# Moving dense steps around the four Gram chunks of each batch tile in a recommendation-model kernel

## The chip, the cores and the metric

One core of one Trainium2 chip runs the whole program. The metric is device time in microseconds (us) of that core, from launch to the last result; lower is better. TensorE runs its own instruction order, written out by hand; ScalarE and VectorE follow it, GpSimd issues the row gathers, and SyncE issues the other transfers.

## What is computed

A batch of 2048 samples. For each sample, 26 rows of 128 numbers are looked up in 26 tables (1,000 to 125,000 rows each), and a dense row of 128 numbers stands beside them as the 27th. All 351 dot products between different rows of one sample, followed by the dense row, go through three layers:

```python
e = jnp.stack([tbl_0[ids[:, 0]], ..., tbl_25[ids[:, 25]]], axis=1)
combined = jnp.concatenate([e, r_dense_x[:, None, :]], axis=1)
z = jnp.einsum('bfd,bgd->bfg', combined, combined)[:, TRIU_I, TRIU_J]
h = jnp.concatenate([z.reshape(B, -1), r_dense_x], axis=1)
h = jnp.maximum(h @ W_top1 + b_top1, 0.0)      # 479 -> 512
h = jnp.maximum(h @ W_top2 + b_top2, 0.0)      # 512 -> 256
y = h @ W_top3                                 # 256 -> 1
```

## The kernel before

The 2048 samples are 16 tiles of 128 (`TILES`), four tiles to a batch (`BT`, four batches). The step list of a tile comes from `tile_steps(t)` (L81); TensorE runs the lists of tiles 0 to 15 in order (L528), and ScalarE walks the same lists for its copies (L656). Below, b is the tile's batch and u its place in it (0 to 3). The steps are:

- **T (t, c)**, `transpose_fill` (L399): seventeen of the tables are looked up by indirect gathers into `gat`, which has two buffers (even and odd tiles). TensorE transposes the gathered columns in five fills of 4, 4, 4, 4 and 1 columns into two PSUM buffers, and ScalarE copies each into `ct` (`copy_fill`, L595). In batch 0 the last fill also holds two extra columns. The gathers of tile t+2 may begin only when the five fills of tile t are transposed (`gather`, L361): the last T of a tile starts 17 gathers on GpSimd (19 for tiles 1 to 3).
- **O (b, m)**, a field, `onehot_products` (L410): nine tables of 1,000 rows are looked up as products with a one-hot matrix. VectorE builds it in eight pieces in an eight-slot ring (`build_chunk`, L695); TensorE runs sixteen 512-column matmuls, and ScalarE copies the product (L571). In batches 1 to 3 a field serves the following batch's four tiles: fields 0 and 1 of batch b+1 run in tile u = 0, fields 2 and 3 in u = 1, 4 and 5 in u = 2, and 6 to 8 in u = 3.
- **G (t, c)**, a Gram chunk, `gram_chunk` (L443): each tile's Gram products come in four chunks of 32 matmuls with 27 columns; one such fp32 matmul stands in the profile as two records, so a chunk is 64 records and a tile 256. ScalarE copies chunks 0 and 2, VectorE 1 and 3 (`copy_gram`).
- **P**, `place_columns` (L581): ScalarE copies the field products of the next tile into `ct`.
- **Z (t-1)**, `turn_pairs` (L483): the pairs of the tile before, picked by VectorE (`pick_pairs`, L717) after its four Gram chunks, are transposed.
- **L (job, n, m)**, a layer block (`layer_block`, L494): four blocks of layer 1, two of layer 2, one of layer 3, for the 512 samples of the batch before (J0 to J6 below). The last batch runs as two tiles together, then one (`E`), then one more as the tail (L547).

`ahead_of(t)` (L149) says how many pieces of the next tile's first field VectorE builds after each Gram chunk.

So a tile of the later batches with u = 1 runs T0, T1, J2, T2, O2, T3, J3, T4, Z, O3, then G0, P, G1, G2, G3. Before the change a step stands between G1 and G2 in tiles 0, 2, 6, 10, 12, 13 and 14 only. Between T4 and G0, tiles 3, 7 and 11 have two fields (and J6 from tile 7 on), tiles 4 and 8 have O1 and J1, tiles 5 and 9 have Z and O3, and tiles 1, 2, 6 and 10 have nothing.

Of the kernel before, what the change touches and what calls it, by code (L numbers as in the profile page):

```python
# [80 lines left out]
def tile_steps(t):  # L81
# [13 lines left out]

    J = L(b - 1) if b else []
# [6 lines left out]
    if t == TILES - 1:  # L103
        return T[0:1] + N[4:5] + T[1:2] + N[5:6] + T[2:3] + Z + T[3:4] + N[6:7] + E[0:4] + T[4:5] + G + E[4:7]
    if last and u == 0:
        return T[0:2] + J[0:0] + T[2:4] + Z + T[4:5] + J[0:2] + G[0:1] + PL + G[1:2] + J[2:3] + G[2:4]
# [37 lines left out]
def onehots_of(t):  # L144

    return [s for s in tile_steps(t) if s[0] == "O" and s[1] > 0]
# [18 lines left out]
def build(nc, dense_t, ids, ids_t, w1, b1, w2, b2, w3, out, tables):  # L165
    with ExitStack() as ctx:
# [83 lines left out]
        def fill_columns(c):  # L250
            return range(c * TCH, min((c + 1) * TCH, NG))

        def extra(t, c):

            return NX if t < BT and c == TF - 1 else 0
# [4 lines left out]
        def gathers_landed(t, c):  # L260

            return sum(len(fill_columns(c)) + extra(i, c) for i in range(t % GS, t + 1, GS))
# [97 lines left out]
        def _(pool):  # L360
            def gather(t):  # L361
# [8 lines left out]
                for c in range(TF):  # L370
                    for i in fill_columns(c):
# [4 lines left out]
                if t < BT:  # L376
                    for e, f in enumerate(ONEHOT[NA:]):
# [3 lines left out]
                        ).then_inc(gathered[t % GS][TF - 1], 16)  # L381
# [16 lines left out]
        def _(pe):  # L398
            def transpose_fill(t, c):  # L399
                cols = fill_columns(c)  # L400
# [9 lines left out]
            def onehot_products(b, m):  # L410
# [16 lines left out]
                if n > 0:  # L427
# [380 lines left out]
```

## Time and profile before

| | |
|---|---|
| median of 3 runs | 675.27 us (670.31 to 675.47) |
| the profiled execution, its own time | 664.23 us |
| its span, first to last instruction | 662.4 us |
| TensorE busy with matmuls | 389.8 us (59%) |
| GpSimd busy (gathers) | 270.1 us (41%) |
| VectorE busy | 233.8 us (35%) |
| ScalarE busy | 185.9 us (28%) |
| mean granted TensorE clock | 0.771 of full speed |

Engine names in the profile: PE is TensorE's matmul, PEld its weight load, DVE VectorE, ACT ScalarE, POOL GpSimd. Idle time before an instruction is shown with what released it; "issue" means that the engine waited for nothing that the profile shows. A granted clock of 1.00 is 2.4 GHz, 0.50 is 1.2 GHz.

### The profile page before, as it was taken

What the parts mean: (1) busy time and instruction counts of PE and PEld (TensorE: products, weight loads), DVE (VectorE), ACT (ScalarE), POOL (GpSimd) and SP (SyncE); (2) the same over time, 40 slices, a digit from 0 to 9 for tenths busy, and PEclk for the clock granted to TensorE, in tenths of its full rate; (3) what the DMA queues carried; (4) which work ended last, traced back from release to release, by engine and by line L of the source; (5) the groups of instructions that cost most, each with busy time, mean ns of one, the idle gap of its engine ahead of it and who ended that gap; (6) DMA issues with size and microseconds to landing.
All of it is one profiled execution on the core that took longest, in us unless ns stands there. A gap on an engine that the chain in (4) does not pass through costs nothing.

```text
span 662.4 us, 12018 instructions
## 1 busy us (share of the span) xinstructions
PE 389.8 (59%) x5327; PEld 277.8 (42%) x5327; DVE 233.8 (35%) x389; ACT 185.9 (28%) x281; POOL 270.1 (41%) x288
## 2 busy tenths in 40 slices
PE   6744548253582847728278294663729545563986
PEld 4533436142371625425156271442417432331675
DVE  7724726052290805216057170521607310010211
ACT  6522314122040503213113130321403231231652
POOL 7772731716335071441705417044260727245000
PEclk9975859577596977958579587795858868695999
DMA  8930312212122120211203112121220101011000
GB/s 223 267 87 19 84 41 42 52 23 69 26 56 62 31 59 25 67 38 27 66 9 82 37 38 53 23 70 37 49 52 1 49 21 48 21 30 40 4 3 2
DMA packets 24196, 33.61 MB, mean 51 GB/s; under 512 B 6528, under 2 KB 17539, under 8 KB 24145
## 3 DMA queue, kind: packets, MB, share of 16 engines
q0 software_dynamic: 8960, 18.37, 11.0%
q1 hardware_dynamic: 15184, 14.48, 9.3%
q8 instruction: 42, 0.69, 0.4%
q14 instruction: 10, 0.07, 0.0%
HBM read 32.82 MB, written 0.01 MB: 50 GB/s over the span
## 4 chain that ended last, share of the span: by engine, by line
PE 44%; issue 29%; ACT 3%; DVE 2%; ACTq 0%; DVEq 0%
PE gram L460 13%; PE prod L431 7%; PE prod L433 6%; PE back L502 5%; PE back L506 3%; PE front L405 3%; PE back L492 2%; ACT ct L600 2%; PE prod L502 1%; DVE ring L708 1%; PE prod L506 1%; PE back L487 1%; ACT h L625 1%; DVE z L722 1%; PE prod L492 0%
## 5 line engine op out<-in xcount | busy, mean ns | idle before, releaser
L372 POOL DMA_INDIRECT gat<-in_tbl,idx x272 | 260.5, 958 | 333.8 <-PE front L405 169.0
L460 PE MATMUL gram<-ct 128*32 128x27 f32 x4096 | 102.4, 214 | 219.1 <-issue 214.5
L460 PEld LDWEIGHTS gram<-ct 128*32 128x32 f32 x4096 | 76.4, 131 | 252.1 <-issue 246.1
L708 DVE TENSOR_SCALAR ring<-idb,rowid 125x516 fp32r<-125x516 int32 x216 | 146.7, 743 | 22.7 <-PE prod L433 21.9
L715 DVE COPY z<-gram 128x216 f32<-128x216 f32 x32 | 12.2, 382 | 357.5 <-PE gram L460 333.8
L431 PE MATMUL prod<-ring,tab_hi 125*128 125x512 f32 x264 | 116.2, 440 | 30.0 <-ACT oh L579 17.0
L433 PE MATMUL prod<-ring,tab_lo 125*128 125x512 f32 x264 | 111.8, 423 | 0.8 <-issue 0.8
L600 ACT COPY ct<-front 128x512 f32<-128x512 f32 (+2 forms) x80 | 72.6, 963 | 21.9 <-PE front L405 16.5
L431 PEld LDWEIGHTS prod<-ring,tab_hi 125*128 125x128 f32 x264 | 55.2, 209 | 47.9 <-issue 34.1
L607 ACT COPY z<-gram 128x216 f32<-128x216 f32 x32 | 11.2, 350 | 213.4 <-remote 115.2
L433 PEld LDWEIGHTS prod<-ring,tab_lo 125*128 125x128 f32 x264 | 55.0, 208 | 12.6 <-issue 1.4
L405 PE MATMUL front<-ident,gat 128*128 128x128 f32 x272 | 44.1, 291 | 5.3 <-ACT ct L600 3.7
L405 PEld LDWEIGHTS front<-ident,gat 128*128 128x128 f32 x272 | 33.6, 149 | 14.9 <-issue 12.5
L579 ACT COPY oh_last<-prod 128x512 f32<-128x512 f32 x14 | 8.2, 586 | 96.7 <-PE prod L433 81.0
L502 PE MATMUL back<-zt,w1z 117*128 117x512 f32 (+2 forms) x84 | 32.8, 526 | 0.0
L579 ACT COPY oh<-prod 128x512 f32<-128x512 f32 x20 | 11.7, 586 | 70.0 <-PE prod L433 45.1
L722 DVE STREAM_TRANSPOSE z<-z 128x864 f32<-128x864 f32 x16 | 30.4, 1902 | 0.8
L589 ACT COPY ct<-oh 128x768 f32<-128x768 f32 x16 | 24.8, 1550 | 0.0
L506 PE MATMUL back<-h,w2s 128*128 128x512 f32 (+2 forms) x56 | 22.2, 537 | 1.5 <-issue 1.5
L502 PEld LDWEIGHTS back<-zt,w1z 117*128 117x128 f32 x84 | 15.6, 195 | 15.8 <-issue 15.5
L702 DVE TENSOR_SCALAR ring<-h,rowid 125x512 fp32r<-125x512 f32 x40 | 17.1, 483 | 4.2 <-remote 1.6
L691 DVE TENSOR_TENSOR tab_lo<-gram,tab_hi 125x512 fp32r<-125x512 f32 x18 | 11.6, 685 | 16.0 <-ACT gram L569 11.7
(73 smaller groups left out, 219.8 us busy)
## 6 DMA issues: line engine op xcount, KB each, us to landing
idb<-in_ids_t SPq DMA_DIRECT2D x27, 258.0 KB
gat<-in_tbl,idx POOLq DMA_INDIRECT x272
oh<-in_tbl SPq DMA_DIRECT2D x3, 448.0 KB
oh<-in_dense_t SPq DMA_DIRECT2D x4, 256.0 KB
gat<-in_tbl SPq DMA_DIRECT2D x2, 448.0 KB
h<-in_tbl SPq DMA_DIRECT2D x2, 448.0 KB
w1z<-in_w SPq DMA_DIRECT2D x1, 702.0 KB
w2s<-in_w SPq DMA_DIRECT2D x1, 512.0 KB
```

The source lines that it names most:

```text
L372: nc.gpsimd.indirect_dma_start(out=gat[:, t % GS, i, :], out_offset=None, in_=tables[GATHERED[i]][:, :], in_offset=bass.IndirectOffsetOnAx ...
L405: ins = nc.tensor.transpose(front[:, (TF * t + c) % 2, n, :], gat[:, t % GS, col, :], ident[:, :])
L431: nc.tensor.matmul(prod[:, :], tab_hi[0:OH_P, m, k, :], ring[0:OH_P, k, 0:SB], start=(k == 0), stop=False)
L433: nc.tensor.matmul(prod[:, :], tab_lo[0:OH_P, m, k, :], ring[0:OH_P, k, 0:SB], start=False, stop=(k == OH_K - 1)).then_inc(used, 1)
L460: ins = nc.tensor.matmul(gram_bank(n)[QUAD * j:QUAD * (j + 1), i, :], one, one[:, 0:NF], start=True, stop=True)
L502: ins = nc.tensor.matmul(dst, w1z[0:ZP, k, units], zt[0:ZP, k, lo:hi], start=False, stop=(k == ZK - 1))
L506: ins = nc.tensor.matmul(dst, w2s[:, k, units], h1[:, k, lo:hi], start=(k == 0), stop=(k == M1 - 1))
L579: nc.scalar.copy(products_home(b, m), prod[:, :]).then_inc(prod_free, 1)
L589: nc.scalar.copy(ct[:, t % 2, :, :, NG + NS:NF].rearrange("p g j e -> p e j g"), src)
L600: nc.scalar.copy(ct[:, t % 2, :, :, cols.start:cols.start + n].rearrange("p g j f -> p f j g"), src).then_inc(front_free, 1)
L708: nc.vector.tensor_scalar(ring[0:OH_P, k, :], idb[0:OH_P, n % IDB, :, 0:IW], rowid[0:OH_P, k:k + 1], None, ALU.is_equal).then_inc(built, 1)
L722: nc.vector.transpose(z2[:, :, 0:QUAD], z1[:, :, :].rearrange("p g f -> p f g")).then_inc(z1_turned, 1)
```

## The change

It rearranges the lists of tiles 1 to 11 and 15, and three smaller things. For tiles 1 to 11 a field or layer block stands between G1 and G2 and one ahead of G0; for tiles 1, 2 and 3 that is one field cut in half (step H): its first eight matmuls ahead of G0, the other eight between G1 and G2. In tiles with u = 3 the place step P moves behind G2. Tile by tile, the steps that change their place:

- tile 1: O3 leaves its place ahead of T4; its halves go ahead of G0 and between G1 and G2
- tile 2: O5, whole between G1 and G2 before, is cut into halves the same way
- tile 3: O7 moves from behind T4 to ahead of it; O8, ahead of G0 before, is cut into halves
- tiles 4 and 8: J1 moves from ahead of G0 to between G1 and G2
- tiles 5 and 9: J3 moves from ahead of T4 to ahead of G0; O3 moves from ahead of G0 to between G1 and G2
- tiles 6 and 10: O4 moves from ahead of T4 to behind it
- tiles 7 and 11: O8 moves from ahead of G0 to between G1 and G2
- tile 15: block E3 moves from ahead of T4 to behind it

Batch 0 gathers and transposes its short fill (one column and the two extra ones) first instead of last. VectorE's building ahead becomes six pieces after G1 for every tile but tile 0. In the tail, layer 2 runs by input block, and each block waits for its own piece of layer 1 instead of for all four.

```diff
     if t == TILES - 1:
-        return T[0:1] + N[4:5] + T[1:2] + N[5:6] + T[2:3] + Z + T[3:4] + N[6:7] + E[0:4] + T[4:5] + G + E[4:7]
+        return T[0:1] + N[4:5] + T[1:2] + N[5:6] + T[2:3] + Z + T[3:4] + N[6:7] + E[0:3] + T[4:5] + E[3:4] + G + E[4:7]
...
     if u == 0:
-        return T[0:2] + O[0:1] + T[2:3] + Z + T[3:4] + J[0:1] + T[4:5] + O[1:2] + J[1:2] + G[0:1] + PL + G[1:4]
+        return T[0:2] + O[0:1] + T[2:3] + Z + T[3:4] + J[0:1] + T[4:5] + O[1:2] + G[0:1] + PL + G[1:2] + J[1:2] + G[2:4]
     if u == 1 and b == 0:
-        return T[0:2] + O[2:3] + T[2:3] + Z + T[3:4] + O[3:4] + T[4:5] + G[0:1] + PL + G[1:4]
+        return T[0:2] + O[2:3] + T[2:3] + Z + T[3:5] + halves(3, 0) + G[0:1] + PL + G[1:2] + halves(3, 1) + G[2:4]
     if u == 1:
-        return T[0:2] + J[2:3] + T[2:3] + O[2:3] + T[3:4] + J[3:4] + T[4:5] + Z + O[3:4] + G[0:1] + PL + G[1:4]
+        return T[0:2] + J[2:3] + T[2:3] + O[2:3] + T[3:5] + J[3:4] + Z + G[0:1] + PL + G[1:2] + O[3:4] + G[2:4]
+    if u == 2 and b == 0:
+        return T[0:4] + Z + O[4:5] + T[4:5] + halves(5, 0) + G[0:1] + PL + G[1:2] + halves(5, 1) + G[2:4]
     if u == 2:
-        return T[0:2] + J[4:5] + T[2:4] + Z + O[4:5] + T[4:5] + G[0:1] + PL + G[1:2] + O[5:6] + G[2:4]
-    return T[0:2] + J[5:6] + T[2:3] + O[6:7] + T[3:4] + Z + T[4:5] + O[7:8] + J[6:7] + O[8:9] + G[0:1] + PL + G[1:4]
+        return T[0:2] + J[4:5] + T[2:4] + Z + T[4:5] + O[4:5] + G[0:1] + PL + G[1:2] + O[5:6] + G[2:4]
+    if b == 0:
+        return T[0:3] + O[6:7] + T[3:4] + Z + O[7:8] + T[4:5] + halves(8, 0) + G[0:2] + halves(8, 1) + G[2:3] + PL + G[3:4]
+    return T[0:2] + J[5:6] + T[2:3] + O[6:7] + T[3:4] + Z + T[4:5] + O[7:8] + J[6:7] + G[0:2] + O[8:9] + G[2:3] + PL + G[3:4]
...
 def ahead_of(t):
-    if t + 1 == TILES or not onehots_of(t + 1):
-        return 0, 0, 0, 0
-    steps = [s for s in tile_steps(t) if s[0] in "GO"]
-    return (0, 6, 0, 0) if steps[-3][0] == "O" else (2, 1, 2, 1)
+    return (2, 1, 2, 1) if t == 0 else (0, 6, 0, 0) if t + 1 < TILES and onehots_of(t + 1) else (0, 0, 0, 0)
...
+        def fill_columns(t, c):
+            part = (c + TF - 1) % TF if t < BT else c
+            return range(part * TCH, min((part + 1) * TCH, NG))
...
-            for i, (_, n, m) in enumerate(TAIL):
-                if n > 1:
-                    pe.wait_ge(tail_free, M1 if n == 2 else M1 + M2)
-                layer_block(tail_banks[i], TAIL_JOB, n, m).then_inc(tail_done, 1)
+            for m in range(M1):
+                layer_block(tail_banks[m], TAIL_JOB, 1, m).then_inc(tail_done, 1)
+            for k in range(M1):
+                pe.wait_ge(tail_free, k + 1)
+                for m in range(M2):
+                    ins = nc.tensor.matmul(tail_banks[M1 + m][:, 0:P], w2s[:, k, m * P:(m + 1) * P], h1[:, k, lo:hi],
+                                           start=(k == 0), stop=(k == M1 - 1))
+                    if k == M1 - 1:
+                        ins.then_inc(tail_done, 1)
+            for k in range(M2):
+                pe.wait_ge(tail_free, M1 + k + 1)
+                ins = nc.tensor.matmul(tail_banks[M1 + M2][0:1, 0:P], w3s[:, k:k + 1], h2[:, k, lo:hi],
+                                       start=(k == 0), stop=(k == M2 - 1))
+            ins.then_inc(tail_done, 1)
```

## Rows read from the trace of the kernel before

**Rows 1.** The page: shares of the chain that ended last, then the gathers' group

```profile
PE 44%; issue 29%; ACT 3%; DVE 2%; ACTq 0%; DVEq 0%
PE gram L460 13%; PE prod L431 7%; PE prod L433 6%; PE back L502 5%; PE back L506 3%; PE front L405 3%; PE back L492 2%; ACT ct L600 2%; PE prod L502 1%; DVE ring L708 1%; PE prod L506 1%; PE back L487 1%; ACT h L625 1%; DVE z L722 1%; PE prod L492 0%
L372 POOL DMA_INDIRECT gat<-in_tbl,idx x272 | 260.5, 958 | 333.8 <-PE front L405 169.0 <-issue 95.9 <-PE front L407 68.9
```

**Rows 2.** Timeline of POOL, tile 7: first and last gather; start us, duration us

```profile
353.36 0.95 POOL L372 DMA_INDIRECT gat<-in_tbl,idx  x1 [21.02 <-PE front L405]
...
373.38 0.95 POOL L372 DMA_INDIRECT gat<-in_tbl,idx  x1 [0.30 <-issue]
```

**Rows 3.** Timeline of PE, tile 7: J6, then Gram matmuls

```profile
356.28 0.62 PE L511 MATMUL back<-h,w3s 128*1 128x128 f32 x16
360.94 0.37 PE L460 MATMUL gram<-ct 128*32 128x27 f32 x19
...
377.33 2.15 PE L460 MATMUL gram<-ct 128*32 128x27 f32 x141 [0.50 <-issue]
381.13 1.28 PE L460 MATMUL gram<-ct 128*32 128x27 f32 x76 [1.64 <-issue]
```

**Rows 4.** Busy time by stretch, Gram alone: gather stretches of tiles 6, 7

```profile
311.40:333.70 22.30, 5.44 (x101) 3.48 (x102) 0.61 0.25 63
353.40:375.60 22.20, 2.69 (x36) 1.95 (x37) 0.74 0.31 75
```

**Rows 5.** Timeline of PE, tile 2 into 3: O5, G2 and G3, then O6

```profile
175.51 0.80 PE L431 MATMUL prod<-ring,tab_hi 125*128 125x512 f32 x1
...
179.89 0.39 PE L431 MATMUL prod<-ring,tab_hi 125*128 125x512 f32 x1
...
181.38 1.31 PE L460 MATMUL gram<-ct 128*32 128x27 f32 x128
...
184.90 0.48 PE L431 MATMUL prod<-ring,tab_hi 125*128 125x512 f32 x1
...
188.69 0.60 PE L405 MATMUL front<-ident,gat 128*128 128x128 f32 x4
```

**Rows 6.** Stretches from last landing to G3, tiles 1, 3, 4, 5, 7, 8, 9, 11

```profile
sum 40.60, PE 26.41; mean PE 3.30
```

**Rows 7.** The same for tiles 2, 6, 10, 12, 13; length, PE busy, PEclk, DMA, GB/s

```profile
173.90:182.70 8.80, 7.61 (x154) 0.66 0.00 0
333.70:343.10 9.40, 8.14 (x172) 0.65 0.01 2
496.50:503.70 7.20, 6.39 (x144) 0.71 0.00 0
...
sum 42.90, PE 37.43; mean PE 7.49
```

**Rows 8.** The same from G3 to the next tile's T4: tiles 5, 7, 3

```profile
299.20:310.60 11.40, 11.40 (x44) 0.85 0.13 25
382.40:394.00 11.60, 10.77 (x46) 0.90 0.13 28
...
218.70:229.20 10.50, 9.74 (x45) 1.00 0.14 27
```

**Rows 9.** The chain in order of time, tile 5: block J3; start us, us

```profile
266.61 0.86 PE back L492 x2
267.47 2.59 PE back L502 x6
```

**Rows 10.** Timeline, tile 15's Gram and the tail

```profile
644.22 1.35 PE L460 MATMUL gram<-ct 128*32 128x27 f32 x133 [0.61 <-ACT ct L600]
...
657.48 2.05 PE L506 MATMUL gram<-h,w2s 128*128 128x128 f32 x16 [0.46 <-ACT h L625]
...
659.99 0.60 PE L511 MATMUL front<-h,w3s 128*1 128x128 f32 x4 [0.46 <-ACT h L625]
```

**Rows 11.** DMA queues between 376 and 384 us: packets, MB, share

```profile
q8 instruction: 2, 0.03, 2.0%
```

More of the change, by code:

```diff
@@ L94, in L, with halves @@
         return [("L", job, 1, m) for m in range(M1)] + [("L", job, 2, m) for m in range(M2)] + [("L", job, 3, 0)]
+    def halves(m, h):
+        return [("H", b + 1, m, h)]
     J = L(b - 1) if b else []
@@ L144, in onehots_of @@
 def onehots_of(t):
-    return [s for s in tile_steps(t) if s[0] == "O" and s[1] > 0]
+    return [s[:3] for s in tile_steps(t) if (s[0] == "O" and s[1] > 0) or (s[0] == "H" and s[3] == 0)]
 def ahead_of(t):
-    if t + 1 == TILES or not onehots_of(t + 1):
-        return 0, 0, 0, 0
-    steps = [s for s in tile_steps(t) if s[0] in "GO"]
-    return (0, 6, 0, 0) if steps[-3][0] == "O" else (2, 1, 2, 1)
+    return (2, 1, 2, 1) if t == 0 else (0, 6, 0, 0) if t + 1 < TILES and onehots_of(t + 1) else (0, 0, 0, 0)
 def order_of(b, m):
@@ L248, in build @@
         y_out = sem("y_out")
-        def fill_columns(c):
-            return range(c * TCH, min((c + 1) * TCH, NG))
+        def fill_columns(t, c):
+            part = (c + TF - 1) % TF if t < BT else c
+            return range(part * TCH, min((part + 1) * TCH, NG))
         def extra(t, c):
-            return NX if t < BT and c == TF - 1 else 0
+            return NX if t < BT and c == 0 else 0
         def extra_rows(t, e):
@@ L260, in gathers_landed @@
         def gathers_landed(t, c):
-            return sum(len(fill_columns(c)) + extra(i, c) for i in range(t % GS, t + 1, GS))
+            return sum(len(fill_columns(i, c)) + extra(i, c) for i in range(t % GS, t + 1, GS))
         def raw_table(m):
@@ L370, in gather @@
                 for c in range(TF):
-                    for i in fill_columns(c):
+                    for i in fill_columns(t, c):
                         nc.gpsimd.indirect_dma_start(
@@ L375, in gather @@
                         ).then_inc(gathered[t % GS][c], 16)
-                if t < BT:
-                    for e, f in enumerate(ONEHOT[NA:]):
+                    for e, f in enumerate(ONEHOT[NA:NA + extra(t, c)]):
                         nc.gpsimd.indirect_dma_start(
@@ L380, in gather @@
                             in_offset=bass.IndirectOffsetOnAxis(ap=idx[:, t, NG + e:NG + e + 1], axis=0),
[L381 removed]
+                        ).then_inc(gathered[t % GS][c], 16)
             nc.gpsimd.iota(rowid_i[:, :], pattern=[[1, OH_K]], base=0, channel_multiplier=OH_K).then_inc(rowid_made, 1)
@@ L399, in transpose_fill @@
             def transpose_fill(t, c):
-                cols = fill_columns(c)
+                cols = fill_columns(t, c)
                 pe.wait_ge(gathered[t % GS][c], 16 * gathers_landed(t, c))
@@ L408, in transpose_fill, with onehot_products @@
                 ins.then_inc(transposed, 1)
-            def onehot_products(b, m):
+            def onehot_products(b, m, chunks=range(OH_K)):
                 n = order_of(b, m)
@@ L426, in onehot_products @@
                     pe.wait_ge(lo_ready, m + 1)
-                if n > 0:
+                if n > 0 and chunks[0] == 0:
                     pe.wait_ge(prod_free, n)
-                for k in range(OH_K):
+                for k in chunks:
                     pe.wait_ge(built, OH_K * n + k + 1)
@@ L535, in _ @@
                         onehot_products(*q)
+                    elif kind == "H":
+                        b, m, h = q
+                        onehot_products(b, m, range(h * OH_K // 2, (h + 1) * OH_K // 2))
                     elif kind == "G":
@@ L596, in copy_fill @@
                 act.wait_ge(transposed, TF * t + c + 1)
-                cols = fill_columns(c)
+                cols = fill_columns(t, c)
                 n = len(cols) + extra(t, c)
@@ L670, in _ @@
                                 copy_halves(m)
+                    elif kind == "H" and q[2] == 1:
+                        copy_products(*q[:2])
                     elif kind == "P":
```

3 lines of the change are left out of this document (2 added, 1 removed).

## The prediction

> **What bounds the kernel now.** I read the page's chain first. 44% of the span is TensorE and 29% "issue", and the gathers' group shows POOL idle for 169.0 us before gathers because it waited for transposes (L405), with 68.9 us more behind L407, the two extra columns of the same step [rows 1]. So POOL waits for TensorE, and TensorE has gaps that nothing explains by a wait.
>
> The timeline of one tile, POOL beside PE, shows the pattern. In tile 7 the seventeen gathers for tile 9 run from 353.36 to 374.33 [rows 2], one every 1.25 us, and nothing can hurry them. In the same time a Gram chunk crawls: 36 of tile 7's 256 records start between 353.4 and 375.6, against 101 in tile 6, where nothing stands ahead of G0 [rows 4]. At 377.33, some 3 us after the last gather ended, 141 records start in 2.15 us [rows 3]. Dense matmuls don't crawl: O7, J6 and O8 lie between T4 (just ahead of 353.36) and the first Gram record at 360.94, with J6 at 356.28 [rows 3], about 8 us for two fields and a small block, their plain price below. I take this as it stands: during gathers Gram is slow and dense work is not, and why is open.
>
> So a tile is a loop of about 40 us: **a gather stretch** of some 22 us that has a fixed length, in which up to 8 us of dense work is free, and **a back stretch** from the last landing to the next T4, which is all on the path. In no tile does Gram pass G1 before the gathers end: with nothing ahead, tile 6 reaches record 101 of the 128 of G0 and G1 [rows 4]. The step between G1 and G2 (I call it the middle step) is therefore paid for in the back stretch, and a step ahead of G0 is free. I cut the back stretch at G3. From the last landing (the cut is 1.2 to 2.8 us behind the end of the last gather) to G3, the eight tiles without a middle step take 40.6 us together, 5.1 each [rows 6]; the five with one take 42.9 us, 8.6 each, from 7.2 (tile 10) to 9.4 (tile 6) [rows 7].
>
> **The change, part by part.** Prices first. A field at full clock takes 188.69 - 184.90 = 3.79 us; O5 of tile 2, straight behind G1, takes 181.38 - 175.51 = 5.87 us, since its first matmuls run at half clock until about 179.9 [rows 5]. A layer block takes 0.86 + 2.59 = 3.45 us [rows 9].
>
> *Middle steps.* After the change tiles 4 to 11 all have a whole one and tiles 1 to 3 half a field. Whole: 8 x 8.58 = 68.6 us. Half: 8.58 less half of 5.87, so 5.65, times 3 is 16.9. Together 85.5 us. Before, tiles 1 to 11 took 40.6 + 8.8 + 9.4 + 7.2 = 66.0 us [rows 6, 7]. **+19.5 us.** The bounds are tile 10's and tile 6's lengths for all of them: 11 x (7.2 - 8.58) = -15 and 11 x (9.4 - 8.58) = +9.
>
> *Units moved into or out of the gather stretch.* O3 of tile 1, and O4 of tiles 6 and 10, leave the part ahead of T4: -3 x 3.79. J3 of tiles 5 and 9: -2 x 3.45. O7 of tile 3 goes in: +3.79. Together **-14.5 us** [rows 5, 9]. What they move into is free because the gathers run 21 us whatever TensorE does [rows 2]; the most that stands there afterwards is O7 and J6 in tile 7, less than today. Without that cover they would cost all of it again, +14.5. The units that leave the gather stretch for the middle (O8, J1, O3 of tiles 5 and 9) are already paid for in the line above.
>
> *The clock behind G3.* Tiles without a middle step come out of the Gram burst still at half clock: tile 5's 11.4 us behind G3 have 0.85 of full clock, tile 7's 11.6 have 0.90, tile 3's 1.00 [rows 8]. Clock 0.85 is 30% of the time at half, 3.4 us; 0.90 is 2.3 us; half of that is lost, 1.7 and 1.2. The other tiles without one lie nearer to tile 3; I take **-3.6 us** in all, between 0 and twice that.
>
> *The stall in the burst.* In tile 7 PE stops for 1.64 us in the middle of the Gram burst, at 381.13 [rows 3]; four more tiles without a middle step have such a stop, none of the five with one has: G2 and G3 together run in 1.31 us behind O5 [rows 5]. Between 376 and 384 us the instruction queue moves two packets [rows 11], so I read it as a wait for instructions. It is inside the lengths above and is not counted again. The Trainium skill (Runtime: NRT & Kernel Launch, "Instruction fetch mechanics") says that crossing from one 16 KiB block of instructions to the next is mostly hidden. The row shows one that is not; by the page the five stops would have another cause, and if that cause followed G2 and G3 behind the middle step, they would come back at up to 5 x 1.64 = 8.2 us, which would make the change a loss.
>
> *The end.* Tile 15's G0 waits for ScalarE's copy of T4 (idle 0.61 us before it [rows 10]; the weight load's share a little more); with E3 between, that wait is covered: -0.7. In the tail layer 2 starts 0.46 us late, and layer 3 waits 0.46 us for both halves [rows 10]; by blocks the first three quarters of layer 2 and half of layer 3 run under these waits: -0.7. Together **-1.4 us**, from -0.6 (one of the two hidden anyway) to -2.
>
> *Edits at nothing.* The short fill first in batch 0 leaves the same 19 gathers and the same transposes; they land a whole tile before they are read, and no wait of T0 for a gather shows. The two extra gathers only change their place on POOL. It costs if POOL is late: T4 now has four columns, some 0.2 us, for three tiles. J3 behind T4 ends later, and SP's load of the next batch's dense rows waits for it, with the id rows of later fields queued behind; they have more than a tile to spare. P behind G2 in tiles 3, 7 and 11 runs on ScalarE under the next tile's first field, or ahead of its copies in tile 12, where the 10 us to T4 are copies: up to +1. Six pieces built behind G1 instead of spread: VectorE builds them while TensorE runs the middle step, and the pairs come after; up to 1.3 us in tile 1 alone, where Z follows four fills. Half a field in `prod` blocks nothing: no other step uses that bank in batch 0.
>
> **The sum.** 19.5 - 14.5 - 3.6 - 1.4 = 0.0 us against the profiled execution's own 664.23 us. That is 11 us below the median of the runs shown, 675.27, and below the lowest of them, so the runs differ by more than the parts of this sum. Put on the median, the forecast is 675.3 us.
>
> **The rivals.**
>
> *No gain, no loss* (the forecast): what leaves the path ahead of T4 comes back behind G1. For it: every tile with a middle step pays it in full [rows 7]. Chance 0.43 for within 1%, about what a measurement of this kernel can tell from no change.
>
> *Faster, by the clock.* If dense work straight behind G1 brings the full clock back as soon as in tile 10 (7.2 us to G3), each middle step costs 1.4 us less, -15 us: 660 us. For it: tile 10's row; against it: tiles 2 and 6 took 8.8 and 9.4 [rows 7]. It decides where full clock returns less than about 2 us after the middle step begins. The Trainium skill (TensorE: Matmul & The Clock Gate, "Why this matters for your kernels") advises against idle gaps between bursts of matmuls, since they throttle the engine; O5's matmuls, slow then fast [rows 5], agree with it. Chance 0.25.
>
> *Faster, by the gather stretch.* If with less ahead of it G0 and G1 get done before the gathers end, the middle step is free too: eight whole ones at 3.5 us, -28 us, 647 us. Against it: tile 6 with nothing ahead doesn't get there [rows 4], and no tile after the change has less ahead. Chance 0.05.
>
> *Slower.* The middle step runs at half clock as long as in tile 6, 9.4 us to G3, and what follows gains nothing: +9 + 3.6, 688 us. It decides where the clock returns 4 us or later after the step begins, as in tile 2 [rows 5]. Chance 0.2.
>
> *Slower, by the stops.* If the five stops of the Gram burst come back at full length behind the middle step, +8.2 us, 683 us; against it: none of the five tiles with a middle step has one, for it: the instruction packets are the same [rows 5, 11]. Chance 0.04, and 0.03 for the smaller waits above (VectorE late for the pairs, ScalarE late by P) with one of these.
>
> **How the numbers follow.** Faster by over 1% 0.30, within 1% 0.43, slower by over 1% 0.27. The range takes both bounds of the middle step with the clock's: 675.3 - 14 to 675.3 + 12, that is 661 to 687; cut off are the free middle steps and the far end of the slower cases. The likeliest case alone lies between 669 and 682.
>
> **What would show it.** In the new profile: from the last landing to G3 about 8.6 us in every tile from 4 to 11, and a middle step that starts after the last gather has ended (right), or under it (the second faster case). A middle field near 3.8 us means the clock case, near 5.9 the slower one. Gram records in the gather stretches between the 36 of tile 7 and the 101 of tile 6 today [rows 4]. No stop of over a microsecond in G2 and G3. T4 of tiles 6 and 10 one field earlier behind G3. The prediction is wrong if the gather stretch changes its length, or if dense work ahead of G0 is slower than 3.8 us a field.

## The result, and the profile after

The changed kernel takes 682.41 us in the median of 18 runs (671.58 to 690.07); the kernel before, beside it, 671.25 us in as many (665.37 to 679.64). The ratio is 1.0106, 95% interval 1.0056 to 1.0157: **slower by about 1%, some 7 us** (the medians differ by 11; the ratio leaves disturbed runs out). The forecast was no change within 1%. The time lies in the range of 661 to 687 us. The ratio lies just beyond the 1%, and its interval reaches to both sides of it, so the runs don't tell the case that had a chance of 0.43 from a small version of the one that had 0.27. The forecast's 675.3 us stood on the median of three runs, 4 us above the 671.25 that before has in eighteen; by chance that brought it 4 us nearer to the time measured. The profiled execution of after took 683.06 us, close to its median; that of before, 664.23 us, was quicker than all eighteen runs. Of the 18.8 us between the two spans (681.2 against 662.4), a part is therefore chance.

From the page of the kernel after, the chain's shares by engine, then the groups of the gathers and of the Gram matmuls (busy, mean ns of one, idle time before them and what ended it):

```profile
PE 55%; issue 36%; ACT 5%; DVE 2%; another core or an unknown queue 2%; DMA 0%; SPq 0%; DVEq 0%; ACTq 0%
L382 POOL DMA_INDIRECT gat<-in_tbl,idx x272 | 259.4, 954 | 346.5 <-PE front L414 244.6
L469 PE MATMUL gram<-ct 128*32 128x27 f32 x4096 | 102.1, 205 | 224.0 <-issue 223.9
```

The picture is that of [rows 1]: GpSimd waits for TensorE's transposes, now 346.5 us in all, and TensorE has gaps ahead of Gram matmuls that no wait explains, 224 us. The gathers themselves are unchanged (259.4 us against 260.5).

The stretches from the last landing to G3, cut as in [rows 6, 7], for all of tiles 1 to 11 of the kernel after (tiles 1, 2, 6, 7 and 10 shown). Columns: length, then busy time of PE, PEld, DVE, ACT and POOL, then PEclk, DMA share, GB/s:

```profile
133.30:141.20 7.90, 6.05 (x169) 4.67 (x169) 4.33 (x7) 1.61 (x4) 0.00 (x0) 0.56 0.01 2
172.00:179.40 7.40, 6.07 (x174) 4.64 (x174) 4.35 (x8) 3.17 (x5) 0.00 (x0) 0.61 0.01 2
...
333.80:344.00 10.20, 8.88 (x197) 7.08 (x197) 4.89 (x7) 3.61 (x5) 0.00 (x0) 0.62 0.01 2
376.50:386.20 9.70, 8.03 (x219) 6.58 (x219) 4.64 (x8) 1.51 (x4) 0.00 (x0) 0.69 0.02 4
...
500.80:511.20 10.40, 8.81 (x201) 7.15 (x202) 4.88 (x7) 3.61 (x5) 0.00 (x0) 0.61 0.01 2
...
sum 99.30, PE 83.64 PEld 62.65 DVE 45.72 ACT 31.04 POOL 0.00; mean PE 7.60 PEld 5.70 DVE 4.16 ACT 2.82 POOL 0.00
...
220.60:230.80 10.20, 9.37 (x43) 6.49 (x44) 9.49 (x15) 6.89 (x8) 0.00 (x0) 1.00 0.14 28
...
304.30:310.50 6.20, 5.91 (x29) 3.55 (x27) 4.25 (x7) 3.64 (x5) 0.00 (x0) 1.00 0.11 14
...
386.20:396.30 10.10, 9.25 (x43) 6.46 (x44) 9.48 (x15) 6.87 (x8) 0.00 (x0) 1.00 0.10 27
...
sum 99.80, PE 92.64 PEld 66.07 DVE 86.80 ACT 54.38 POOL 0.00; mean PE 7.72 PEld 5.51 DVE 7.23 ACT 4.53 POOL 0.00
```

Below the first sum stand the stretches from G3 to the next T4 (tiles 3, 5 and 7 of the twelve from tile 0 to 11), which answer to [rows 8].

- From the last landing to G3, tiles 1 to 11 take 99.3 us; before they took 66.0 [rows 6, 7]. **That is +33.3 us; the forecast had +19.5.** The eight whole middle steps sit in stretches of 76.8 us together, 9.6 each (priced at 8.58); the three halves in 22.5, 7.5 each (priced at 5.65).
- From G3 to the next T4 the sum is 99.8 us, and 117.3 in the same twelve stretches of before. **That is -17.5 us; the forecast had -14.5 - 3.6 = -18.1.** The granted clock is now 1.00 in all of them but the last (0.80), also in those of tiles 5 and 7, which had 0.85 and 0.90 in [rows 8].

The two make +15.8 us where the forecast had +1.4. Behind tile 12 nothing was changed but E3 and the tail. Yet the end, from tile 14's T4 to the last matmul, took 43.8 us against 38.8 in this execution of after, which had half clock for some 10 us of the tail. Five of the experiments below end in the same way; four of them took 37.4 to 37.5 us for that part, the fifth 38.0.

The timeline of PE in the kernel after shows where the middle steps lose: tile 2's half field, then tile 6's whole field, the first matmul of tile 10's, and two rows of the tail. Columns: start us, us, engine, line, operation, and idle time ahead:

```profile
174.51 0.80 PE L440 MATMUL prod<-ring,tab_hi 125*128 125x512 f32 x1
175.10 0.63 PE L442 MATMUL prod<-ring,tab_lo 125*128 125x512 f32 x1
...
177.66 0.44 PE L442 MATMUL prod<-ring,tab_lo 125*128 125x512 f32 x1
178.03 1.31 PE L469 MATMUL gram<-ct 128*32 128x27 f32 x128
...
335.62 0.90 PE L469 MATMUL gram<-ct 128*32 128x27 f32 x49 [0.50 <-issue]
336.45 0.80 PE L440 MATMUL prod<-ring,tab_hi 125*128 125x512 f32 x1
...
341.31 0.53 PE L442 MATMUL prod<-ring,tab_lo 125*128 125x512 f32 x1
341.68 0.39 PE L440 MATMUL prod<-ring,tab_hi 125*128 125x512 f32 x1
...
342.70 1.31 PE L469 MATMUL gram<-ct 128*32 128x27 f32 x128
...
503.55 0.80 PE L440 MATMUL prod<-ring,tab_hi 125*128 125x512 f32 x1
...
671.83 2.93 PE L511 MATMUL front<-zt,w1z 117*128 117x128 f32 x12 [0.57 <-ACT zt L638]
...
676.64 1.95 PE L570 MATMUL gram<-h,w2s 128*128 128x128 f32 x16
```

The whole field starts at 336.45 and its full clock comes back only at about 341.3, nearly 5 us later. It lasts 342.70 - 336.45 = 6.25 us, where a field at full clock takes 3.79 [rows 5]. The half field is nearly over when full clock comes back: 3.52 us for eight matmuls. G2 and G3 follow without a stop in all tiles from 1 to 11, in 1.31 us (1.51 in tile 1).

The Gram matmuls alone, in the gather stretches of tiles 6 and 7 of the kernel after (length, PE busy, PEclk, DMA share, GB/s), answer to [rows 4]:

```profile
311.60:333.80 22.20, 4.34 (x76) 0.64 0.27 66
354.30:376.50 22.20, 4.21 (x54) 0.68 0.31 75
```

### The profile page after: what moved, and what is told of

It reads as the page before. It is cut to its first block, busy times and chain, and to the rows that moved or that the text cites. A ratio compares the mean times of both kernels' runs of the same rounds, so it can differ in the third digit from the quotient of the medians.

```text
span 681.2 us, 12019 instructions
## 1 busy us (share of the span) xinstructions
PE 405.7 (60%) x5327; PEld 285.9 (42%) x5327; DVE 234.7 (34%) x389; ACT 186.3 (27%) x281; POOL 269.6 (40%) x288
## 4 chain that ended last, share of the span: by engine, by line
PE 55%; issue 36%; ACT 5%; DVE 2%; another core or an unknown queue 2%; DMA 0%; SPq 0%; DVEq 0%; ACTq 0%
PE gram L469 15%; PE prod L440 11%; PE prod L442 10%; PE back L511 5%; PE front L414 3%; PE back L515 3%; PE back L501 2%; ACT ct L623 2%; PE prod L515 1%; PE prod L511 1%; DVE ring L727 1%; ACT h L648 1%; DVE z L747 1%; PE back L496 1%
## 5 line engine op out<-in xcount | busy, mean ns | idle before, releaser
L382 POOL DMA_INDIRECT gat<-in_tbl,idx x272 | 259.4, 954 | 346.5 <-PE front L414 244.6
L469 PEld LDWEIGHTS gram<-ct 128*32 128x32 f32 x4096 | 74.0, 120 | 261.3 <-issue 260.2
L733 DVE TENSOR_SCALAR ring<-idb,rowid 125x516 fp32r<-125x516 int32 x216 | 146.6, 743 | 27.7 <-PE prod L442 26.6
L440 PE MATMUL prod<-ring,tab_hi 125*128 125x512 f32 x264 | 121.6, 461 | 28.8 <-issue 12.0
L442 PE MATMUL prod<-ring,tab_lo 125*128 125x512 f32 x264 | 116.2, 440 | 0.0
L440 PEld LDWEIGHTS prod<-ring,tab_hi 125*128 125x128 f32 x264 | 58.3, 221 | 45.7 <-issue 30.6
L623 ACT COPY ct<-front 128x512 f32<-128x512 f32 (+2 forms) x80 | 72.7, 969 | 15.6 <-PE front L414 7.7
L442 PEld LDWEIGHTS prod<-ring,tab_lo 125*128 125x128 f32 x264 | 58.2, 220 | 12.4
L414 PE MATMUL front<-ident,gat 128*128 128x128 f32 x272 | 42.6, 283 | 5.7 <-ACT ct L623 5.7
L414 PEld LDWEIGHTS front<-ident,gat 128*128 128x128 f32 x272 | 32.2, 143 | 15.0 <-issue 12.5
L511 PE MATMUL back<-zt,w1z 117*128 117x512 f32 (+2 forms) x84 | 35.6, 564 | 0.0
L511 PEld LDWEIGHTS back<-zt,w1z 117*128 117x128 f32 x84 | 17.7, 220 | 18.8 <-issue 18.1
L727 DVE TENSOR_SCALAR ring<-h,rowid 125x512 fp32r<-125x512 f32 x40 | 17.5, 487 | 7.2 <-remote 4.5
L501 PE MATMUL back<-oh,w1d 128*128 128x512 f32 (+2 forms) x28 | 17.3, 706 | 3.1 <-ACT zt L638 2.4
```

Of the source, the lines that this page charges most:

```text
L382: nc.gpsimd.indirect_dma_start(out=gat[:, t % GS, i, :], out_offset=None, in_=tables[GATHERED[i]][:, :], in_offset=bass.IndirectOffsetOnAx ...
L414: ins = nc.tensor.transpose(front[:, (TF * t + c) % 2, n, :], gat[:, t % GS, col, :], ident[:, :])
L440: nc.tensor.matmul(prod[:, :], tab_hi[0:OH_P, m, k, :], ring[0:OH_P, k, 0:SB], start=(k == 0), stop=False)
L442: nc.tensor.matmul(prod[:, :], tab_lo[0:OH_P, m, k, :], ring[0:OH_P, k, 0:SB], start=False, stop=(k == OH_K - 1)).then_inc(used, 1)
L469: ins = nc.tensor.matmul(gram_bank(n)[QUAD * j:QUAD * (j + 1), i, :], one, one[:, 0:NF], start=True, stop=True)
L501: nc.tensor.matmul(bank[:, 0:hi - lo], w1d[:, m * P:(m + 1) * P], oh[:, b % 2, 0, lo:hi], start=True, stop=False)
```

## The experiments

**Theory:** a middle step is paid for on the path because Gram crawls while gathers run, and it is dear because the dense work behind the crawl begins at half clock. **Rivals:** that the loss comes from the other parts of the change; that the half clock costs the same wherever the dense work stands; that the crawl has nothing to do with the gathers. The first four kernels move middle steps, the next three change the gathers, the last two draw the conclusion.

### Seven whole middle steps alone

The kernel before, with O8 of tiles 3, 7 and 11, J1 of tiles 4 and 8, and O3 of tiles 5 and 9 between G1 and G2, and of the rest of the change only VectorE's six pieces built behind G1, and P behind G2 in tiles 3, 7 and 11.

```diff
-        return ... + T[4:5] + O[1:2] + J[1:2] + G[0:1] + PL + G[1:4]
+        return ... + T[4:5] + O[1:2] + G[0:1] + PL + G[1:2] + J[1:2] + G[2:4]
...
-        return ... + O[7:8] + J[6:7] + O[8:9] + G[0:1] + PL + G[1:4]
+        return ... + O[7:8] + J[6:7] + G[0:2] + O[8:9] + G[2:3] + PL + G[3:4]
```

> The kernel before with only the seven moves from ahead of G0 to between G1 and G2: O8 in tiles 3, 7 and 11, J1 in tiles 4 and 8, O3 in tiles 5 and 9 (P behind G2 in the first three, VectorE's six pieces behind G1). Theory (what stood free under the gathers is now paid in full, half of it at half clock): by the changed kernel's own lengths a middle step takes 10.9 us from the last gather's end to G3 against 6.9 without, 4 us each, 28 us less 3 us of clock regained behind G3: about 696 us, 3.5 to 4% slower. By the forecast's term, 8.6 against 5.1: 24.5 less 3.6, 3% slower. Rival (the middle step gives back what it costs, and the change is slow for another of its parts): within 1% of the kernel before.

697.62 us (687.92 to 699.45), ratio 1.0469 (1.0387 to 1.0552): slower by 26 to 31 us. The stretches from the last landing to G3 in the seven tiles, tile 3 first:

```profile
213.70:222.40 8.70, 7.53 (x198) 6.21 (x198) 4.60 (x7) 1.43 (x4) 0.00 (x0) 0.72 0.01 2
...
sum 64.30, PE 54.84 PEld 40.21 DVE 27.56 ACT 13.49 POOL 0.00; mean PE 7.83 PEld 5.74 DVE 3.94 ACT 1.93 POOL 0.00
```

In before the same seven took 37.7 us. Leaving the gather stretch brings nothing back, as the gathers take their 20.9 us all the same; standing between G1 and G2 costs 26.6 us, 3.8 each. So the middle steps alone would have made the kernel clearly slower, and the other parts of the change bring some of it back.

### Six of them undone in the kernel after

The kernel after, with J1 of tiles 4 and 8, O3 of tiles 5 and 9, and O8 of tiles 7 and 11 ahead of G0 again. The halves and the fields of tiles 6 and 10 stay; P of tiles 7 and 11 stands behind G0 again.

```diff
-        return ... + O[1:2] + G[0:1] + PL + G[1:2] + J[1:2] + G[2:4]
+        return ... + O[1:2] + J[1:2] + G[0:1] + PL + G[1:4]
...
-        return ... + J[3:4] + Z + G[0:1] + PL + G[1:2] + O[3:4] + G[2:4]
+        return ... + J[3:4] + Z + O[3:4] + G[0:1] + PL + G[1:4]
```

> The kernel after, with the whole middle steps of tiles 4, 5, 7, 8, 9 and 11 ahead of G0 again; the halves of tiles 1 to 3 and the fields between G1 and G2 of tiles 6 and 10 stay. Theory (a middle step is paid for in full, since nearly all of it runs at half clock, and seven of them alone cost 26 us, 3.7 each): 682 - 6 x 3.7 = 660 us, about 0.983 of the kernel before. Rival (the full clock that a middle step brings back is worth what the step costs, so that without it the half clock only moves behind G3, as it did with the step behind G3): within 1% of the kernel after, 676 to 688 us, about 1.01 of the kernel before. If between, the difference by six is the net price of a middle step. In the trace: from the last landing to G3 some 4 to 7 us in these six tiles instead of 9 to 10, and behind G3 a stretch at half clock again.

666.8 us (653.83 to 671.62) where the kernel before took 681.09 beside it: ratio 0.9896 (0.9828 to 0.9963). Against the 1.0106 of the kernel after that is 2.1% less, some 14 us or 2.4 per step. It lies between the theory's 22 and the rival's nothing, so that difference is the net price. The six tiles' stretches from the last landing to G3, then the same from G3 to the next T4:

```profile
250.50:255.30 4.80, 3.35 (x198) 3.03 (x198) 1.71 (x4) 2.56 (x4) 0.00 (x0) 0.50 0.01 3
...
sum 35.50, PE 20.84 PEld 19.20 DVE 13.57 ACT 16.68 POOL 0.00; mean PE 3.47 PEld 3.20 DVE 2.26 ACT 2.78 POOL 0.00
...
415.10:426.30 11.20, 11.20 (x40) 7.56 (x41) 8.60 (x15) 3.82 (x5) 0.00 (x0) 0.79 0.11 25
...
sum 48.90, PE 46.17 PEld 31.48 DVE 42.27 ACT 23.85 POOL 0.00; mean PE 7.69 PEld 5.25 DVE 7.04 ACT 3.98 POOL 0.00
```

In after the same stretches are 56.2 and 45.6 us. The steps free 20.7 us ahead of G3 and give back 3.3 behind it, at a clock down to 0.79: 17.4 us net, 2.9 each. The stop comes back as well. Tile 7 of this kernel, timeline of PE, against [rows 3]:

```profile
368.96 2.15 PE L469 MATMUL gram<-ct 128*32 128x27 f32 x142 [0.49 <-issue]
372.55 1.27 PE L469 MATMUL gram<-ct 128*32 128x27 f32 x76 [1.44 <-issue]
```

### All middle steps of tiles 1 to 11 ahead of G0

The kernel after, with its order ahead of T4, but every middle step of tiles 1 to 11 joined to what stands ahead of G0 (the halves whole again, P ahead of O5 in tiles 2, 6 and 10 and behind G0 in tiles 3, 7 and 11).

```diff
-        return T[0:2] + J[4:5] + T[2:4] + Z + T[4:5] + O[4:5] + G[0:1] + PL + G[1:2] + O[5:6] + G[2:4]
+        return T[0:2] + J[4:5] + T[2:4] + Z + T[4:5] + O[4:5] + PL + O[5:6] + G[0:4]
```

> The changed kernel with one thing moved: the step between G1 and G2 of tiles 1 to 11 (whole fields there, no halves) stands ahead of G0 instead; in tiles with u = 2 the place step P comes ahead of it. Theory (the gather stretch hides dense work, and a step behind G1 is paid in full, mostly at half clock): from the last gather's end to G3 a tile takes about 7.1 us instead of 10.9, so eight whole steps give 8 x 3.8 = 30 us and three halves 5 us; some 4 us are lost again to half clock behind G3 and some to stops in the Gram burst. About 650 us, 3 to 4% under the kernel before. Rival (the step between the Gram chunks is what keeps the stops and the half clock away, and costs little itself): the stops and the slow clock come back in eight tiles and the time stays within 1% of the changed kernel's.

651.15 us (645.93 to 657.11), ratio 0.9736 (0.9512 to 0.9961). This is as the theory had it, and faster than both kernels, though four runs leave a wide interval. The ratio is 3.7% below that of the kernel after, some 25 us. The sums of the eleven stretches to G3 and of the twelve from G3 to T4, with tile 1's row of the second kind:

```profile
sum 59.60, PE 37.43 PEld 34.02 DVE 26.43 ACT 23.55 POOL 0.00; mean PE 3.40 PEld 3.09 DVE 2.40 ACT 2.14 POOL 0.00
...
133.40:143.70 10.30, 9.96 (x38) 7.74 (x38) 9.35 (x15) 4.64 (x6) 0.00 (x0) 0.63 0.12 27
...
sum 116.60, PE 108.35 PEld 77.00 DVE 101.88 ACT 50.78 POOL 0.00; mean PE 9.03 PEld 6.42 DVE 8.49 ACT 4.23 POOL 0.00
```

Against the kernel after, 39.7 us are gone ahead of G3, and 16.8 come back behind it, where the transposes and dense steps now take the half clock (0.63 in tile 1). The net is 22.9 us for eleven steps. So the rival on the clock is partly right: the half clock must be left somewhere, and the dense step that leaves it pays. But what has to be repaid is less than half of what the step costs between G1 and G2.

### The middle steps behind G3

The kernel after, with the middle steps of tiles 1, 2, 4, 5, 6, 8, 9 and 10 behind G3. VectorE builds nothing ahead in those tiles; TensorE waits for its pieces no longer for that (4.0 us in all for those of the later batches, 3.9 in the kernel after).

```diff
-        return ... + O[4:5] + G[0:1] + PL + G[1:2] + O[5:6] + G[2:4]
+        return ... + O[4:5] + G[0:1] + PL + G[1:4] + O[5:6]
```

> The changed kernel with the step between G1 and G2 of tiles 1, 2, 4, 5, 6, 8, 9 and 10 moved behind G3 (VectorE then builds nothing ahead there). Same work on the same path, so only its clock and the stops in the Gram burst differ. Theory (the step is dear because it runs at half clock): the step costs 4 to 4.5 us instead of 5.7, G2 and G3 cost 0.6 us more and a stop of about 1.4 us comes in most tiles: within 1% of the changed kernel. Rival (a dense step ahead brings the full clock back for what follows, and its own price is no more than it saves): the clock returns later, everything behind G3 starts slow, and the time is 8 us or more above the changed kernel's.

684.87 us (683.51 to 686.94), ratio 1.0264 (1.014 to 1.0388), its interval overlapping that of the kernel after: no difference is shown. The eight tiles' stretches from G3 to T4, tile 1 first:

```profile
139.50:150.60 11.10, 10.30 (x46) 8.30 (x46) 10.91 (x18) 4.73 (x7) 0.00 (x0) 0.81 0.09 17
...
sum 104.50, PE 102.20 PEld 71.55 DVE 88.79 ACT 37.70 POOL 0.00; mean PE 12.78 PEld 8.94 DVE 11.10 ACT 4.71 POOL 0.00
```

These tiles took 66.4 us there in the kernel after: +38.1 behind G3, while some 31 us (72.7 to about 42) are gone ahead of it. As forecast for a step that stays on the path, it gains nothing by moving within the back stretch. By these stretches it is even some 7 us dearer behind G3, where stops of 1.4 to 1.8 us return in the Gram burst of four of the eight tiles; by the runs that is not shown.

### Fewer gathers

The kernel before, with 9 of the 17 gathers of each tile from tile 4 on; the other columns keep the rows of earlier tiles.

```diff
-                    for i in fill_columns(c):
+                    for i in (fill_columns(c) if t < BT or c not in (2, 3) else []):
```

> The kernel before with 9 of the 17 gathers of each tile from tile 4 on (the second and third fill's eight columns are not gathered again, so those columns are stale and the output is not the reference's). Theory (Gram crawls because gathers run, and the loop waits for them): the gather stretch of tiles 2 to 13 is 8 x 1.25 = 10 us shorter, Gram bursts right behind it, and the time falls by about 120 us, to 550. Rival (Gram's crawl is its own, after some idle time or at half clock, and gathers only run beside it): Gram still needs its 24 us and the time falls by less than 20 us.

533.38 us in two runs, ratio 0.7986 (0.7847 to 0.8124); the forecast of that theory was 550, the rival's less than 20 us under the kernel before. TensorE does the same work (5327 records), so it is the gathers' length that sets the loop, by more than the theory said.

### Plain transfers in place of the gathers

The kernel before, where from tile 4 on GpSimd issues a plain transfer of the first 128 rows of the same table in place of each gather, so those columns hold the wrong rows.

```diff
+                        if t >= BT:
+                            nc.gpsimd.dma_start(gat[:, t % GS, i, :], tables[GATHERED[i]][0:P, :]
+                                                ).then_inc(gathered[t % GS][c], 16)
+                            continue
```

> The kernel before with the indirect gathers of tiles 4 to 15 replaced by plain transfers of the table's first 128 rows into the same place, still issued by GpSimd (wrong rows, so the output is not the reference's). If the crawl comes from GpSimd preparing transfers, Gram crawls as long as GpSimd issues, however short or long that is. If it comes from looking up indices one row at a time, Gram runs at its burst rate (256 records in under 4 us) and the time falls by 14 us a tile or more, to under 520 us.

446.55 us (439.71 and 453.39), where under 520 was expected without a crawl. The timeline of this kernel, GpSimd and then TensorE in tile 7's stretch, the Gram matmuls alone while GpSimd issues, and the two groups of the page, one fence each:

```profile
318.29 8.94 POOL L373 DMA_DIRECT2D gat<-in_tbl  x17 [17.34 <-PE front L409]
...
322.70 1.62 PE L464 MATMUL gram<-ct 128*32 128x27 f32 x163
326.95 1.22 PE L464 MATMUL gram<-ct 128*32 128x27 f32 x93 [2.62 <-issue]
```

```profile
318.30:327.30 9.00, 1.97 (x203) 1.86 (x206) 0.38 (x1) 0.34 (x1) 1.00 0.58 170
```

```profile
L373 POOL DMA_DIRECT2D gat<-in_tbl x204 | 107.5, 536 | 154.2 <-PE front L409 118.9
...
L464 PE MATMUL gram<-ct 128*32 128x27 f32 x4096 | 51.5, 199 | 53.2 <-issue 48.6
```

**This settles the crawl.** GpSimd is as busy and the data land faster (170 GB/s against some 66 in the gather stretches of after), yet 203 Gram records start in 9 us, 163 of them in one run of 1.62 us, at full clock. The crawl belongs to the indirect gathers, not to GpSimd issuing transfers, nor to data landing. What in them does it (their lists of rows, the scattered addresses, the way GpSimd makes the transfers) was not separated.

### The same transfers issued by ScalarE

The kernel before, where ScalarE issues the plain transfers of tile t+2 behind its copy of tile t's last fill, and GpSimd gathers nothing from tile 4 on.

```diff
+                if c == TF - 1 and BT <= t + GS < TILES:
+                    for d in range(TF):
+                        for i in fill_columns(d):
+                            nc.scalar.dma_start(gat[:, t % GS, i, :], tables[GATHERED[i]][0:P, :]
+                                                ).then_inc(plain[t % GS][d], 16)
```

> The kernel before with the gathers of tiles 4 to 15 replaced by plain transfers of the same size into the same place (the table's first 128 rows, so the output is not the reference's), issued by ScalarE behind its copy of the last fill, so that GpSimd is idle from tile 4 on. If the crawl comes from GpSimd's part in the gathers, it is gone: Gram runs at its burst rate while the same bytes land, a tile takes some 18 us, and the whole under 420 us. If it comes from data landing in the memory that TensorE reads, Gram crawls for as long as the transfers land.

476.64 us, ratio 0.7141 (0.7061 to 0.722), missing the 420 that was expected. The Gram group of its page:

```profile
L464 PE MATMUL gram<-ct 128*32 128x27 f32 x4096 | 49.8, 197 | 50.8 <-issue 46.4
```

The idle time ahead of Gram is the same as with GpSimd's plain transfers, 46.4 us against 48.6 (224 in the kernel after, 219 before), so who issues them doesn't matter to the crawl. Why 420 was missed is argued, not measured: the first four tiles keep their gathers, and ScalarE's issuing stands in the way of its copies, as 15% of the chain that ended last is ScalarE's queue.

### Everything dense ahead of G0

If the gather stretch is where dense work is free, all of a tile's dense work belongs there, the steps between the fills too. The kernel after, with T0 to T4 back to back in tiles 1 to 13, every field and layer block between T4 and G0, and nothing between the Gram chunks but P.

```diff
-        return T[0:2] + J[4:5] + T[2:4] + Z + T[4:5] + O[4:5] + G[0:1] + PL + G[1:2] + O[5:6] + G[2:4]
+        return T[0:5] + Z + J[4:5] + O[4:5] + PL + O[5:6] + G[0:4]
...
-        return T[0:2] + J[5:6] + T[2:3] + O[6:7] + T[3:4] + Z + T[4:5] + O[7:8] + J[6:7] + G[0:2] + O[8:9] + G[2:3] + PL + G[3:4]
+        return T[0:5] + Z + J[5:6] + O[6:8] + J[6:7] + O[8:9] + G[0:1] + PL + G[1:4]
```

> The changed kernel with every field and layer block of tiles 1 to 13 that data allow placed between T4 and G0, the five fills back to back, and nothing between the Gram chunks. Theory (dense work is free anywhere in the 21 us of gathers): behind the gathers there is only the Gram burst (7 us) and five fills (5 us), a tile takes about 34.5 us instead of 40, and the whole some 610 us. Rival (dense matmuls crawl too once the gathers have run for 9 us, which no tile has tried so far): a third field in the gather stretch takes two to four times its 3.8 us, the gather stretch ends with dense work still to do, and the gain is under 15 us.

**589.24 us (581.96 to 594.62), ratio 0.8751 (0.858 to 0.8921)**: 12.5% faster than the kernel before, a larger gain than the 610 us expected. The timeline of POOL (tile 6's first and last gather, tile 7's first), and of PE in tile 7:

```profile
279.07 0.95 POOL L382 DMA_INDIRECT gat<-in_tbl,idx  x1 [13.14 <-PE front L414]
...
299.08 0.95 POOL L382 DMA_INDIRECT gat<-in_tbl,idx  x1 [0.30 <-issue]
310.71 0.95 POOL L382 DMA_INDIRECT gat<-in_tbl,idx  x1 [10.68 <-PE front L414]
...
325.42 0.50 PE L440 MATMUL prod<-ring,tab_hi 125*128 125x512 f32 x1 [3.69 <-ACT oh_last L602]
...
335.44 0.80 PE L440 MATMUL prod<-ring,tab_hi 125*128 125x512 f32 x1 [3.91 <-ACT oh_last L602]
```

A gather stretch is as long as ever (279.07 to 300.03, 21 us); GpSimd's wait between two stretches falls from 21.02 us [rows 2] to 13.14 and 10.68. A period is 31 to 37 us in most tiles instead of some 40. Tile 7 takes 40.3: its second and third field each wait for ScalarE's copy of the field before out of the one product bank.

A last kernel put J5 between fills 2 and 3 and J6 between two fields in tiles 7 and 11, to cover that wait.

```diff
-        return T[0:5] + Z + J[5:6] + O[6:8] + J[6:7] + O[8:9] + G[0:1] + PL + G[1:4]
+        return T[0:2] + J[5:6] + T[2:5] + Z + O[6:7] + J[6:7] + O[7:9] + G[0:1] + PL + G[1:4]
```

> The kernel with everything ahead of G0 (589 us), with block J5 of tiles 7 and 11 back between the second and third fill and J6 between the first and second field. In those two tiles five steps did not fit under the gathers: G1 came 11.2 and 6.8 us behind the last gather instead of 4. Theory (a gather stretch holds a limited amount of work, about three fields and no more): G1 comes about 4 us behind the last gather's end there too, J5 costs 3.5 us on the path, and two tiles win 3 us each: about 584 us, the best version. Rival (it was the wait of a field for the product bank of the one ahead, not the amount): the wait stays and nothing is won, 592 us.

595.98 us, ratio 0.8914 (0.8831 to 0.8996): nothing won. Tile 7's period falls from 40.3 to 34.3 us, but those of tiles 6, 10 and 11 grow by 2.3 to 2.8, and the bank's wait stays, as the rival had it. ScalarE's copy of tile 7's second field, and the third field behind it:

```profile
330.74 0.58 ACT L602 COPY oh_last<-prod 128x512 f32<-128x512 f32 x1 [11.61 <-remote]
...
331.38 0.80 PE L440 MATMUL prod<-ring,tab_hi 125*128 125x512 f32 x1 [11.03 <-issue]
```

## What the prediction had right, and the step that failed, point by point

**The loop was read rightly in the main.** Most dense work is free under the gathers, Gram crawls there, and a step between G1 and G2 is paid for in the back stretch. Moving all dense work into the stretch gained 12.5%, and taking the gathers' indirection away took the crawl with it.

**The step that failed is the size of the middle steps, "+19.5 us".** The stretches to G3 measure +33.3 us, 13.8 more. Each has three parts: from the last landing to the first matmul of the middle step, the step itself, and G2 with G3.

| us, mean | to the step | the step | G2 and G3 |
|---|---|---|---|
| the five tiles of before that set the price, 8.58 | 1.4 | 5.9 | 1.3 |
| after, eight whole steps, 9.6 | 2.7 | 5.6 | 1.3 |
| after, three halves, 7.5 (priced at 5.65) | 2.6 | 3.5 (2.94) | 1.4 |

So what was too small is the time ahead of the step: 1.3 us in each of the eight tiles and 1.2 in each of the three, some 14 us in all. The price of the steps themselves was right in sum: the whole ones came out 0.3 us cheaper each, the halves 0.6 dearer.

- *The time ahead of the step.* In the five tiles of before it is 1.6, 2.2, -1.6, 2.5 and 2.3 us. The -1.6 is tile 10, with nothing ahead of its G0: all 128 records of G0 and G1 were done in time, 49 of them in the 0.6 us before the first gather began, and its middle field began at 494.87, 0.4 us before the last gather ended (495.28) and 1.6 before the cut at 496.50:

```profile
494.87 0.58 PE L431 MATMUL prod<-ring,tab_hi 125*128 125x512 f32 x1 [0.51 <-issue]
496.27 0.59 PE L433 MATMUL prod<-ring,tab_lo 125*128 125x512 f32 x1 [0.82 <-issue]
```

  So "In no tile does Gram pass G1 before the gathers end" was wrong for the very tile whose 7.2 us lowered the mean. After the change the eight tiles have 54 to 86 records done at the last landing, and the time ahead of the step is 2.4 to 3.0 us. Tile 10 itself goes from 7.2 to 10.4, as O4 now stands ahead of its G0, and its middle field starts 2.75 us behind the landing (503.55 against 500.80). The very move that the forecast booked as free took the Gram records out of the gather stretch. The kernel with seven whole steps alone, another execution, has nearly the same parts: 2.5, 5.3 and 1.3 us.
- *Half fields.* They were priced at "half of 5.87". But the half that stands behind G1 is the slow one: [rows 5] show O5 at half clock for its first 4.4 us. The average over a field was used where its first half was wanted.
- *The clock* came between the two rivals' points ("less than about 2 us" and "4 us or later" after the step begins): by the granted clock, full speed returned 2.8 to 5.3 us after the start of the eight whole steps, in tiles 6, 8 and 10 over 4. The mean is 3.7 us, against about 4 in the five of before, so the clock is not what made the stretches longer. Tile 10 of before was no example of an early clock, as the rival took it: there the clock came back 5.8 us after the field began, the latest of the five. Its 7.2 us came from the early start. The stretches came out near the slower case's 9.4 us, but not by its cause.

The Trainium skill (TensorE: Matmul & The Clock Gate, "Why this matters for your kernels") warns that idle gaps between bursts of matmuls throttle the engine. The trace agrees in kind: behind the Gram records of tile 6 in the kernel after, with gaps of up to 1.9 us between them, field matmuls take 0.63 us, and 0.39 later.

**The units moved, "-14.5", and the clock behind G3, "-3.6", were right in sum:** -17.5 us measured. The kernel with six steps undone shows the first alone: its tiles 4 to 11 have 67.3 us from G3 to T4, against 80.9 before, so 13.6 less, with half clock still in four of these tiles (granted clock 0.79 to 0.97). Not quite free, though: the six stretches to G3 are 35.5 us there and 32.2 before.

**No middle step under the gathers** is right after the change: in every tile from 1 to 11 it starts behind the last landing, so the case that made it free, at 0.05, didn't come. **No stop in the burst** is right as well: G2 and G3 take 1.31 to 1.51 us behind every middle step, and the stop returns where the step is taken away (1.44 us in tile 7). (Of the stops over a microsecond, before has four in these tiles, in 3, 5, 7 and 8, where the prediction counts five.) Two instruction packets moved in tile 7's stretch to G3 in the kernel after as well (376 to 386.2 us), one of them beside the field, and no stop followed. That agrees with the reading as a wait for instructions, covered by dense matmuls, without proving it.

**The end, "-1.4":** from tile 14's T4 four of the five kernels that end in the same way take 37.4 to 37.5 us against 38.8, which is 1.4 less. The kernel after's own execution hid it by its half clock.

**"Dense matmuls don't crawl"** holds early in a gather stretch, and not at its end. The first matmuls of tile 10's field, shown above, start 1.4 us apart. And in tile 7 O8 runs at its plain price until Gram starts at 360.94 [rows 3], but ScalarE's copy, which waits for the field, starts 8 us later:

```profile
368.94 0.59 ACT L579 COPY oh_last<-prod 128x512 f32<-128x512 f32 x1 [8.90 <-remote]
```

In the sum it stands only inside tile 10's 7.5 us from G1 to G2, one of the five that make 5.9.

**The sum.** With the stretches as measured, 33.3 - 17.5 - 1.4 = +14.4 us, against the forecast's 0.0; the tail's half clock stands on top of it in the one execution of after. The runs have +7 us by their ratio: the execution of before, on which all this is measured, was 7 us quicker than its median. On its median of 671.25, 14.4 less 7 is the 7 us that the runs have. So the chance of 0.43 for no change stood on a term that was 13.8 us too small. (The range's lower end, 14 us under the forecast, is not the sum of the bounds named for it, -15 for the middle steps and up to -3.6 more for the clock; nothing hangs on it here.) The runs that moved steps alone bound the price of a whole one from both sides, 2.4 us net (six undone) and 3.7 to 4.5 (seven alone).

## What to carry to other kernels

Where a fixed stretch of gathers makes small matmuls crawl, put every dense step into that stretch and nothing but the small matmuls behind it; here that was worth 12.5%, while spreading dense steps among the Gram chunks lost 1%. Price a step from a tile that will look like it after the change (what stands ahead of it, which half of it, at which clock), not from the mean over tiles that look different, and look up where in each of these tiles the step began. And when a move is booked as free, ask what it pushes out of the free stretch.

## What the runs showed of the hardware

- Beside indirect gathers, 27-column matmuls start at 36 to 101 records in 22 us [rows 4]; beside as many plain transfers from the same engine 203 start in 9 us, at full clock. A plain transfer takes GpSimd 0.54 us, an indirect one 0.95 us and a gap of 0.30 us.
- The half clock that follows the crawl is not lost with the step that pays for it: moved ahead of G0, eleven steps free 39.7 us, and 16.8 come back behind G3. Why tile 1 stays at 0.63 there and tile 2 at 0.98 is open.
- Late in a gather stretch dense work is not quite free either. With everything ahead of G0, the last matmul of tile 7's first field starts at 321.33 us, but the copy that waits for the field starts only at 324.78 (ScalarE's timeline of that kernel):

```profile
324.78 0.59 ACT L602 COPY oh_last<-prod 128x512 f32<-128x512 f32 x1 [6.02 <-remote]
```

  The next field has the same, 3.8 us behind the end of its matmuls. With J5 and J6 moved, the copy of tile 7's second field starts 10 us behind it; in the kernel before, O8 of tiles 7 and 11 shows 8 and 5 us. Every other field of that kernel's tiles 1 to 11 is copied at once, and so is every field of tiles 5 to 11 beside GpSimd's plain transfers. So by these records TensorE's completions come late there. Why is open.
- The first stage is uneven: tile 0's T4 starts at 37 to 71 us in the profiled executions, which all have the same list for that tile; at tile 1's T4 they lie between 101 and 119 us, so about half of it is made up behind it. The cause was not looked for.
